# Top-k attention: norms and choosing on GpSimd, scores as 32-row products, the film bias product issued twice

**Profile.** The page is one execution under the profiler, slowest core; times in us unless marked ns, Lnnn a source line. Parts: engine busy times, 40 slices in busy tenths (PEclk is TensorE's granted clock), DMA queues, the critical chain, the costliest instruction groups (busy, mean ns, idle before and its releaser), DMA issues.

```text
span 1472.1 us, 49263 instructions
## 1 busy us (share of the span) xinstructions
PE 1315.6 (89%) x17517; PEld 1012.5 (69%) x17517; DVE 1092.2 (74%) x4511; ACT 906.6 (62%) x1997; POOL 708.8 (48%) x1359
## 2 busy tenths in 40 slices
PE   6999999999757777788878799989999999999997
PEld 5788888888646444444546667667777777788885
DVE  6878878887432999999989743348889998866664
ACT  5666666565424776777413355455788888855553
POOL 3655555576444888776457421114434333333330
PEclk9999999999867998999989899999999999999999
DMA  8050000000444000800030010000000000000000
GB/s 193 3 129 0 0 0 1 3 28 14 123 136 119 15 15 17 187 1 1 2 69 1 1 38 0 0 1 2 3 2 0 0 3 3 2 10 7 7 15 23
DMA packets 67152, 43.15 MB, mean 29 GB/s; under 512 B 24746, under 2 KB 63492, under 8 KB 66884
## 3 DMA queue, kind: packets, MB, share of 16 engines
q1 hardware_dynamic: 58628, 33.97, 9.4%
q0 software_dynamic: 2048, 4.20, 1.0%
q10 hardware_dynamic: 6336, 3.15, 0.7%
HBM read 28.71 MB, written 12.58 MB: 28 GB/s over the span
## 4 chain that ended last, share of the span: by engine, by line
PE 60%; DVE 20%; ACT 8%; issue 7%; POOL 2%; DMA 1%; another core or an unknown queue 1%; DVEq 0%; SPq 0%; ACTq 0%; POOLq 0%
DVE arena L1711 5%; PE ps L2698 4%; PE ps L2350 4%; PE ps L337 4%; PE ps L344 4%; DVE arena L1705 4%; PE ps L386 4%; PE ps L2341 4%; PE ps L2705 4%; PE ps L366 4%; PE ps L2779 3%; PE ps L377 3%; PE ps L357 2%; PE ps L2759 2%; PE ps L2692 2%
## 5 line engine op out<-in xcount | busy, mean ns | idle before, releaser
L3211 POOL TENSOR_TENSOR arena<-arena 128x512 f32<-128x512 f32 x64 | 67.9, 1060 | 109.3 <-DVE arena L3133 109.3
L1711 DVE MATCH_REPLACE8 arena<-arena 128x64 f32<-128x64 f32 x512 | 101.7, 208 | 0.5 <-issue 0.2
L2203 DVE TENSOR_SCALAR_CACHE_REDUCE thr_hits<-thr_abs,thr_candidate 128x512 bf16<-128x512 f32 (+1 forms) x248 | 101.7, 476 | 0.0
L2350 PEld LDWEIGHTS ps<-arena,toeplitz 128*128 128x128 f32 x512 | 63.4, 192 | 21.8 <-issue 12.2
L1705 DVE MAX8 arena<-arena 128x8 f32<-128x64 f32 x512 | 75.8, 210 | 2.9 <-issue 2.0
L2423 ACT ACTIVATE toeplitz<-ps,arena 128x512 f32<-128x512 f32 x64 | 42.3, 685 | 57.8 <-PE ps L2341 57.7
L616 POOL TENSOR_TENSOR arena<-arena 128x1024 f32<-128x1024 f32 x32 | 61.4, 1919 | 33.8 <-DVE arena L557 33.8
L538 DVE TENSOR_REDUCE arena<-ps 128x16 f32<-128x1024 f32 x32 | 39.1, 1223 | 51.3 <-PE ps L357 51.3
L2698 PE MATMUL ps<-arena,toeplitz 96*128 96x128 f32 x512 | 70.5, 281 | 7.4 <-ACT arena L2932 5.1
L3185 POOL TENSOR_TENSOR ln_veps<-ln_mv,eps 128x1 f32<-128x1 f32 x64 | 12.3, 192 | 128.6 <-DVE ln_mv L2971 128.5
L386 PEld LDWEIGHTS ps<-arena 128*64 128x64 f32 x1024 | 60.3, 139 | 19.7 <-issue 11.3
(11 more groups left out here) (472 smaller groups left out, 4223.6 us busy)
## 6 DMA issues: line engine op xcount, KB each, us to landing
toeplitz<-ssm_toeplitz_scratch SPq DMA_DIRECT2D x2, 2048.0 KB, 18.1
arena<-L_ffn_packed SPq DMA_DIRECT2D x24, 128.5 KB, 3.1
toeplitz<-L_ffn_packed SPq DMA_DIRECT2D x24, 128.5 KB, 2.1
f_rows<-arena SPq DMA_DIRECT2D x2, 1536.0 KB, 9.5
f_outs<-arena ACTq DMA_DIRECT2D x12, 256.0 KB, 2.3
ssm_toeplitz_scratch<-ssm_padded_kernel SPq DMA_DIRECT2D x1, 2048.0 KB, 11.3
out<-x_res SPq DMA_DIRECT2D x8, 256.0 KB, 2.3
arena<-ctx SPq DMA_DIRECT2D x2, 768.0 KB, 5.9
```

The costliest lines, as they stand in the source:

```text
L1711: ins = V.match_replace(W2[:, s, h, :], m8[:, r, h, :], src[:, s, h, :], TAKEN)
L2203: ins = V.tensor_scalar(self.hits[:, j, at:at + n], self.abs[:, at:at + n], self.cand[:, c:c + 1].bitcast(F32), 0.0, ALU.is_ge, ALU.add, a ...
L2350: last = nc.tensor.matmul(ps[:, 3 + x % 2, j * P:(j + 1) * P], hT[:, u % 3, j * P:(j + 1) * P], w2[:, x, c, :], start=(c == 0 and j == 0), ...
L3211: G_.tensor_tensor(probs, probs, rc[:, s, :].unsqueeze(2).to_broadcast([P, heads, CTX]), ALU.mult).then_inc(s_prob.sem, 1)
```

**Timings so far.**

| what | us |
|---|---|
| three timed runs | 1464.69, 1471.19, 1470.05 |
| median | 1470.05 |
| span of the profiled execution | 1472.1 |
| PE busy, share of the span | 1315.6, 89% |
| DVE busy | 1092.2, 74% |
| ACT busy | 906.6, 62% |
| POOL busy | 708.8, 48% |
| first and last start of L1714, once a tile (32 tiles) | 478.6, 714.6 |

**Computes.**

```python
H, DH, K_TOP = 4, 32, 32
Q = (x_text @ Wq).reshape(Bb, Tt, H, DH)
K = (x_vision @ Wk).reshape(Bb, Gg, H, DH)
scores = jnp.einsum('bthd,bghd->bhtg', Q, K) / np.sqrt(DH)
scores = jnp.where(vision_mask[:, None, None, :], scores, -jnp.inf)
topv, topi = jax.lax.top_k(scores, K_TOP)
probs = jax.nn.softmax(topv, axis=-1)
attn = jnp.zeros_like(scores).at[bi, hi, ti, topi].set(probs)
attn_mean = attn.mean(axis=1)
c_t = jnp.einsum('btg,bgd->btd', attn_mean, x_vision @ Wv) * text_mask[..., None]
x = layernorm(x_text, g_norm_in, b_norm_in)
scale_in, shift_in = jnp.split(c_t @ W_film_in + b_film_in, 2, axis=-1)
x = x * (1.0 + mod_gate * scale_in) + mod_gate * shift_in
y = s4d(x, ...)            # then a second modulation, a feed-forward block and norms
```

**Modification.** The norms: GpSimd works out both reciprocal deviations at once, in two columns, and applies both norms itself; gain, shift and a constant of the first norm of the two are folded into the film weights in the preparation. ScalarE copies the normalised tile into `U`. The choosing: the negated maximum and the selection of the chosen exponentials go from VectorE to GpSimd, and the sums over heads and their reciprocals come one round later, in the next tile's step. The scores: eight products of 32 rows (one for each head and sequence) in place of two of 128 rows against a block-diagonal key tile, whose four scaled copies on ScalarE become one copy. The film product and its copy move to the start of a later step, and the bias product in front of it is issued twice into the same PSUM bank; the second starts the bank anew.

```diff
+    def norm(e, t, s):
+        e.wait_ge(ln_rstd_done.sem, ln_rstd_done.at(t + 1))
...
+        nc.gpsimd.tensor_scalar(k.xn[:, s, 0, :], k.x[:, t, :], k.mv[:, 0, s, 0:1], k.rstd[:, 0, 2 * s:2 * s + 1],
+                                ALU.subtract, ALU.mult).then_inc(ln_out_done.sem, 1)
+        nc.gpsimd.tensor_scalar(XS[:, t, :], k.x[:, t, :], k.mv[:, 0, s, 0:1], k.rstd[:, 0, 2 * s + 1:2 * s + 2],
+                                ALU.subtract, ALU.mult).then_inc(b_out.sem, 1)
...
-    def keep_u(e, t, s):
...
-    def rstd_u(e, t, s):
...
-    def norm_in(e, t):
...
+    def negate_max(e, t, s):
+        e.wait_ge(tk.sem, tk.at(16 * t + 2))
+        e.nop(nofuse=True)
+        nc.gpsimd.tensor_scalar(nm[:, s, :], m8[:, 0, :, 0], -SCALE, None, ALU.mult).then_inc(nm_done.sem, 1)
+
+    def choose(e, t, s):
+
+        e.wait_ge(tk.sem, tk.at(16 * t + 16))
+        nc.gpsimd.tensor_scalar(flat(W2[:, s, :, :]), flat(W2[:, s, :, :]), TAKEN, None, ALU.is_equal).then_inc(c_step.sem, 1)
+        e.wait_ge(e_done.sem, e_done.at(t + 1))
+        e.wait_ge(c_step.sem, c_step.at(t + 1))
         e.nop(nofuse=True)
+        nc.gpsimd.tensor_tensor(flat(EX[:, s, :, :]), flat(W2[:, s, :, :]), flat(EX[:, s, :, :]), ALU.mult).then_inc(sel_done.sem, 1)
...
     def pool_step(e, t, s):
 
         o = 1 - s
+        negate_max(e, t, s)
         if more(t, 1):
             mask_scores(e, t + 1, o)
-        if more(t, 2):
-            keep_u(e, t + 2, s)
-        if more(t, 2):
-            norm_in(e, t + 2)
+        if more(t, 3):
+            norm(e, t + 3, o)
         if more(t, 2):
             e.wait_ge(v_full.sem, v_full.at(t + 1))
             e.nop(nofuse=True)
             ctx_copy(t + 2, s)
-        if more(t, 4):
-            rstd(e, ln_sems, t + 4, s, 0)
-            e.wait_ge(b_out.sem, b_out.at(t + 3))
-            rstd_u(e, t + 4, s)
-        if not (isinstance(t, int) and t == 0):
-            modulate(e, t - 1, o)
         if isinstance(t, int) and t < route.PAIRS:
             route.pool_pair(e, t)
+        if not (isinstance(t, int) and t < 2):
+            modulate(e, t - 2, s)
+        if more(t, 4):
+            rstd(e, t + 4, s)
+        choose(e, t, s)
...
         topk_round(e, t, s, 0)
+        if not (isinstance(t, int) and t == 0):
+            head_sums(e, t - 1, o)
...
-            norm_a(e, t + 3, o)
         topk_round(e, t, s, 2)
         if more(t, 4):
+            e.wait_ge(b_out.sem, b_out.at(t + 3))
             aggregate_a(e, t + 4, s)
         topk_round(e, t, s, 3)
-        e.wait_ge(e_done.sem, e_done.at(t + 1))
-        e.wait_ge(tk.sem, tk.at(16 * t + 16))
-
-        V.scalar_tensor_tensor(flat(EX[:, s, :, :]), flat(W2[:, s, :, :]), TAKEN, flat(EX[:, s, :, :]), ALU.is_equal, ALU.mult).then_inc(sel_done.sem, 1)
+
+    def head_sums(e, t, s):
+        V = nc.vector
         e.wait_ge(sel_done.sem, sel_done.at(t + 1))
+        e.nop(nofuse=True)
         V.tensor_reduce(sums[:, s, :], EX[:, s, :, :], AX.X, ALU.add).then_inc(n_step.sem, 1)
...
     def act_keys(e, t, s):
 
         e.wait_ge(k_full.sem, k_full.at(t + 1))
-        for h in range(H):
-            last = nc.scalar.activation(kbd[:, s, :, h, :], ps[:, 2, 0:P].rearrange("p (b j) -> p b j", b=2), ACT.Copy,
-                                        scale=head_of[:, h:h + 1])
-        last.then_inc(k_laid.sem, 1)
+        nc.scalar.copy(kT[:, s, :], ps[:, 2, 0:P]).then_inc(k_laid.sem, 1)
...
     def act_step(e, t, s):
 
         o = 1 - s
-        film = not (isinstance(t, int) and t == 0)
+        chosen = not (isinstance(t, int) and t == 0)
+        if more(t, 2):
+            e.wait_ge(xt_full.sem, xt_full.at(t + 3))
+            nc.scalar.copy(k.xnT[:, s, 0:P], ps[:, 0, 0:P]).then_inc(xt_laid.sem, 1)
+            act_keys(e, t + 2, s)
+        if not (isinstance(t, int) and t < 2):
+            act_film(e, t - 2, s)
         if more(t, 1):
             act_scores(e, t + 1, o)
         e.wait_ge(v_full.sem, v_full.at(t + 1))
         nc.scalar.copy(vs[0:CTX, s, :, :].rearrange("p b d -> p (b d)"), ps[0:CTX, 4, 0:2 * D]).then_inc(v_laid.sem, 1)
-        if film:
+        if chosen:
             act_scale(e, t - 1, o)
         if more(t, 2):
-            e.wait_ge(xt_full.sem, xt_full.at(t + 3))
-            nc.scalar.copy(k.xnT[:, s, 0:P], ps[:, 0, 0:P]).then_inc(xt_laid.sem, 1)
-            act_keys(e, t + 2, s)
-        if film:
-            e.wait_ge(a_full.sem, a_full.at(t))
-            nc.scalar.copy(aT[0:CTX, o, :], ps[0:CTX, 5, 0:P]).then_inc(a_laid.sem, 1)
+            act_query(e, t + 2, s)
         e.wait_ge(nm_done.sem, nm_done.at(t + 1))
         for h in range(H):
             last = nc.scalar.activation(EX[:, s, h, :], W[:, s, h, :], ACT.Exp, bias=nm[:, s, h:h + 1], scale=SCALE)
         last.then_inc(e_done.sem, 1)
-        if film:
-            e.wait_ge(c_full.sem, c_full.at(t))
-            nc.scalar.copy(cT[:, o, :], ps[:, 6, 0:P]).then_inc(cT_laid.sem, 1)
-        if more(t, 2):
-            act_query(e, t + 2, s)
+        if chosen:
+            act_turned(e, t - 1, o)
         if more(t, 3):
-            act_norm_u(e, t + 3, o)
-        if film:
-            act_film(e, t - 1, o)
+            act_keep_u(e, t + 3, o)
+        if chosen:
+            act_context(e, t - 1, o)
...
     def pe_scores(e, t, s):
...
         for b in range(2):
-            last = T.matmul(ps[64 * b:64 * b + 64, 3, 0:H * CTX], qT[:, s, 64 * b:64 * b + 64], flat(kbd[:, s, b, :, :]), start=True, stop=True)
+            toks = slice(64 * b, 64 * b + 64)
+            for h in range(H):
+                rows = slice(DH * h, DH * h + DH)
+                last = T.matmul(ps[toks, h, SC:SC + CTX], qT[rows, s, toks], kT[rows, s, toks], start=True, stop=True)
         last.then_inc(s_full.sem, 1)
...
     def pe_film_bias(e, t):
         e.wait_ge(f_laid.sem, f_laid.at(t))
+        for n in range(1):
+            T.matmul(ps[:, 7, :], first_row, wfraw, start=True, stop=True)
         T.matmul(ps[:, 7, :], first_row, wfraw, start=True, stop=False)
...
     def pe_step(e, t, s):
 
         o = 1 - s
-        film = not (isinstance(t, int) and t == 0)
+        chosen = not (isinstance(t, int) and t == 0)
+        if more(t, 2):
+            pe_turn(e, t + 2, s)
+            pe_keys(e, t + 2, s)
+        if not (isinstance(t, int) and t < 2):
+            pe_film(e, t - 2, s)
         if more(t, 1):
             pe_scores(e, t + 1, o)
...
         if more(t, 2):
-            pe_turn(e, t + 2, s)
-            pe_keys(e, t + 2, s)
-        if film:
+            pe_query(e, t + 2, s)
+        if chosen:
             pe_film_bias(e, t - 1)
             pe_attn(e, t - 1, o)
             pe_context(e, t - 1, o)
-        if more(t, 2):
-            pe_query(e, t + 2, s)
-        if film:
-            pe_film(e, t - 1, o)
```

More of the change, by code:

```diff
@@ L132, in allocate @@
     k.eps = k.sb("eps", [P, GT])
+    k.eps2 = k.sb("eps_of_two_norms", [P, 2])
     k.xn = k.sb("xn", [P, 2, GT, D])
@@ L210, in pool @@
         e.wait_ge(zero.sem, zero.at(6))
+        nc.gpsimd.memset(k.eps2[:, 0:1], EPS).then_inc(zero.sem, 1)
+        nc.gpsimd.memset(k.eps2[:, 1:2], EPS * EPS / (1.0 + EPS)).then_inc(zero.sem, 1)
+        e.wait_ge(zero.sem, zero.at(8))
     def turn(n, bank):
@@ L1427, in attention_ssm @@
     mg = cv.f32(1)
-    head_of = cv.f32(H)
     first_row = k.ssm.t2[:].rearrange("p a c n -> p (a c n)")[:, 0:P]
@@ L1437, in attention_ssm @@
     qT = cv.f32(2, P)
-    kbd = cv.f32(2, 2, H, CTX)
+    kT = cv.f32(2, P)
     W = cv.f32(2, H, CTX)
@@ L1452, in attention_ssm @@
     hid_bank, out_bank = (1, 2, 4), (3, 7)
-    w_in, w2_in, prep = sem("w_loaded", None), sem("masks_loaded", None), sem("prepared", 7)
+    w_in, w2_in, prep = sem("w_loaded", None), sem("masks_loaded", None), sem("prepared", 9)
     prep_p, prep_t, prep_tt = sem("prepared_pool", 1), sem("text_mask_turned", 1), sem("text_mask_laid", 1)
     ln_sems = [sem("ln_" + n) for n in ("stats", "mv", "veps", "rstd", "out")]
-    ln_stats_done, ln_mv_done, _, ln_rstd_done, ln_out_done = ln_sems
-    b_step, b_rstd, b_out = sem("ln2_step", 3 * TILES), sem("ln2_rstd"), sem("ln2_out")
+    ln_stats_done, ln_mv_done, ln_ve_done, ln_rstd_done, ln_out_done = ln_sems
+    b_out = sem("ln2_out")
     u_kept, c_laid = sem("u_kept"), sem("ctx_tile")
@@ L1520, in ctx_copy, with rstd @@
         nc.gpsimd.tensor_copy(cg[:, s, :], k.ctxT[:, bass.ts(t, P)]).then_inc(c_laid.sem, 1)
[L1522 to L1526, removed]
+    def rstd(e, t, s):
+        two, rs = k.veps[:, 0, 2 * s:2 * s + 2], k.rstd[:, 0, 2 * s:2 * s + 2]
+        e.wait_ge(ln_mv_done.sem, ln_mv_done.at(t + 1))
+        nc.gpsimd.tensor_tensor(two, k.mv[:, 0, s, 1:2].to_broadcast([P, 2]), k.eps2[:], ALU.add).then_inc(ln_ve_done.sem, 1)
+        e.wait_ge(ln_ve_done.sem, ln_ve_done.at(t + 1))
+        nc.gpsimd.tensor_tensor(rs, two, k.half[:, 0:2], ALU.pow).then_inc(ln_rstd_done.sem, 1)
+    def norm(e, t, s):
+        e.wait_ge(ln_rstd_done.sem, ln_rstd_done.at(t + 1))
```

(115 more changed lines are left out.)

**Outcome.** The kernel now needs 0.62% more time.

The kernel became slower: 1475.13 us median of 20 runs (1467.77 to 1478.44) against 1464.66 of 20 (1460.70 to 1471.28); ratio 1.0062, 95% interval 1.0049 to 1.0076, so about 10.5 us.

What follows compares the result with a forecast made beforehand. VectorE was taken to bound the changed stage, with other engines taking its place after the change. Early -6, late +5 and drain +2 gave about +1 us, no change: 1470 us, range 1450 to 1488.

Steps and rivals of the forecast that it cites:

- VectorE bounds the stage, and loses 1.2 us a tile: Changed stage: VectorE, busy 19.61 and 18.90 of 20 us, sheds some 1.2 us a tile, waits included.
- GpSimd gains about what it loses: Early tiles: GpSimd loses about 2.4 us of norm steps, gains two norms, a comparison and a product, about the same.
- the early tiles fall from 8.0 to 7.6 us, 6 us in all: Early tiles, beside the gathers: 7.6 us instead of 8.0, so 15 tiles gain 6 us.
- The early tiles take 8.0 us before: Tiles with gathers, kernel before: 8.0 us each, read from ten in 80 us.
- TensorE's second bias makes the late tiles 0.3 us longer, 5 us: Late tiles: second bias product adds 1.02 us on TensorE; 17 tiles lose 0.3 us each, 5 us.
- The ring of TensorE and ScalarE: Late tiles: film to context products with ScalarE copies between; 5.8 + 1.0 and 0.5 of hand-overs, about 7.3 us.
- The strongest rival named beforehand: Early tiles gain nothing, second bias wholly in every late step, 17 x 1.02 us: 1487 us; chance of slower 0.29.
- A longer drain, 2 us: Behind the last tiles: the longer drain costs about 2 us.

Runs made afterwards that it cites:

- the second profile of before: The kernel before, run again unchanged to get another profile; this execution took 1470.96 us.

**Why the prediction was wrong.**

The prediction was no change, 1470 us; the kernel went from 1464.66 to 1475.13 us. **The main cause: in the 15 early tiles, beside the gathers of the layer before, GpSimd was already busy almost without a break, and the change gave it 0.8 us more a tile than it took away. These 15 steps went from 117.5 to 129.85 us.** (A step here runs from the start of GpSimd's score mask in one tile to the same start in the next; the 16 steps behind are the late ones.) When the second of the two norms alone was moved to VectorE, the early steps took 120.39 us and the kernel 1467.80; when the choice, the selection of the chosen exponentials, alone went back to VectorE, they took 106.22 us and the kernel 1450.35.

That 1475.13 us lies only 5 us from the 1470 forecast is luck: 1470 rests on the median of three runs of before, 1470.05, and over twenty runs that kernel took 1464.66. The change was forecast as 6 us gained early, 5 lost late and 2 lost behind the tiles, and the profiles show 12.4 lost, 0.2 lost and 1.0 gained.

- *VectorE bounds the stage, and loses 1.2 us a tile.* The relief came: over the early steps VectorE's work fell from 110.00 to 96.28 us, 0.9 us a tile. What was missed is that it was not alone: GpSimd, read as 16.83 of 20 us busy, had the rest filled with gaps between its own dependent instructions and ahead of its gathers. One early tile before took 8.52 us on GpSimd from mask to mask; in 80 us it waited 1.2 us for other engines ahead of its gathers. A busy share of 84% read as slack was none.
- *GpSimd gains about what it loses; the early tiles fall from 8.0 to 7.6 us, 6 us in all.* This is the step that failed. Read from start to start, and without the first deviation, which both kernels work out, GpSimd lost 2.9 us a tile, not 2.4, and gained 3.7: two norms 1.55, the choice 1.83, the negated maximum 0.20, and 0.10 because the two deviations at once take longer than one. The norms were never priced: with 0.73 to 0.9 us for each of the choice's two operations, "about the same" leaves 0.6 to 0.9 us for both norms together. A product of two 128x128 tiles takes GpSimd 0.46 us, and one norm, a tile with two per-row scalars, 0.80. Nor did any row show that the early tiles would take 7.6 us. Instead of 6 us gained there were 12.4 lost.
- *The early tiles take 8.0 us before.* They took about 8.4 from start to start; ten instructions in an 80 us window were read as ten whole periods. The length of a step is better taken from two starts of the same instruction.
- *TensorE's second bias makes the late tiles 0.3 us longer, 5 us.* The ring of TensorE and ScalarE, each waiting for the other's results, was forecast at 7.3 us and came at 7.13 a step, 7.08 to 7.16 before: no loss. The term that was too large is TensorE's own work, 6.8 us a tile with the second product: it was busy 101.10 us in the 16 steps, 6.3 each. The scores, taken to cost the same, took 0.37 us in place of 0.65, and the two bias products start 0.87 us apart instead of 1.02. With the second product taken out alone these steps took 6.81 us, so it does cost 0.3 us a late step, but only of what they had gained otherwise. How much of that gain came from the change's other parts, and how much from the granted clock (0.92 and 0.94 in the late steps before, 0.99 after), is not separated. The kernel still took 1475.33 us without the second product: it is not what made the kernel slower. The strongest rival named beforehand, a second bias in full in every late step and 1487 us, did not come.
- *A longer drain, 2 us.* The last modulation of the stage came 22.9 us after tile 31's mask (732.4 - 709.47) instead of 19.7 (723.9 - 704.18 in the second profile of before), 3.2 us later. Nothing of it reached the end: VectorE's copies of the convolution, the work that follows the tiles, start 39.1 us after that mask (748.6), against 39.9 and 40.2 before, since VectorE has other work to finish first.

The sum by the profiles is 12.4 early, 0.2 late and -1.0 up to the copies, 11.6 us, where the medians differ by 10.5.

**What to carry to other kernels.**

Before work is moved to an engine that looks 84% busy, follow that engine through one period, instruction by instruction: if nothing but its own work stands between two starts of the same instruction, nearly every added microsecond counts. Here 1.83 us taken off GpSimd shortened an early tile by 1.7, and 0.8 us by 0.6. Price each moved operation by its own form on the new engine, since a norm cost 0.34 us on VectorE and 0.80 on GpSimd. When a change moves several things, the one whose return pays most may be a single one: with the choice alone back on VectorE the same kernel was 14.3 us faster than the kernel before.

**What was not expected of the hardware.**

On GpSimd a one-tile operation with per-row scalars was slower than an operation on two whole tiles: 0.80 us for the norm of 128x128 (782 and 806 ns) against 0.46 for products of 128x128, and 874 ns for the comparison of 128x256 with a constant against 727 for the product of the same size. The Trainium skill, GPSIMD Engine Reference, section Engine selection, says that GpSimd is about twice slower than VectorE for two-input operations, while one-input ones run roughly at line rate. The traces disagree for the norm, which has one input tile: it took 0.80 us on GpSimd and 338 ns on VectorE, a ratio of 2.4.

Raising to a power on GpSimd took 0.72 us for two columns and 0.55 to 0.58 for one. The second column added 0.14 to 0.17 us, so one power of two columns is cheaper than two powers of one, 1.1 us together.

The eight score products of 32 rows, 16 passes of 64 columns, took 0.37 us together, though each pass is recorded at 241 ns; the two products of 128 rows before, four passes of 256 columns, took 0.65 to 0.66. Both send 1024 columns through TensorE. The Trainium skill, TensorEngine Tiling (Array Packing), section When to Use Tiling, states that a contraction of 32 allows fourfold row tiling. As many columns in little more than half the time agree with passes running side by side; the profile models the ends of passes, so it does not show the overlap directly.

A lower TensorE clock cost the early tiles little: from 480 to 580 us the mean granted clock was 0.76 with one bias product and 0.90 with two, between the levels of 1.2 and 2.4 GHz, and the early steps took 131.13 and 129.85 us.
